# Where a graph layer sums its nodes: TensorE products of each block, or nine wide GpSimd passes and one product at the end of group 0

**Trace summary.** One profiled execution on the slowest core, in us unless ns is written; L12 is line 12 of the kernel. 1 busy time (PEld: TensorE's weight loads), 2 busy tenths in 40 slices (PEclk: granted clock), 3 DMA queues, 4 the chain that ended last, 5 costly groups with the idle time before them and its releaser, 6 DMA issues.

```text
span 379.1 us, 7902 instructions
## 1 busy us (share of the span) xinstructions
PE 371.9 (98%) x3021; PEld 286.5 (76%) x3021; DVE 230.2 (61%) x741; ACT 193.6 (51%) x423; POOL 53.1 (14%) x97
## 2 busy tenths in 40 slices
PE   5999999999999999999999999999999999999997
PEld 5988999888888888888888888885445555454566
DVE  5999999998778778778778768757101210110111
ACT  2999895677687686686686686642201000000000
POOL 3921000032030030010120120110310000000000
PEclk9999999999999999999999999999999999999999
DMA  7799999919999679302977964000899950000000
GB/s 249 64 99 146 119 161 109 109 11 194 110 108 109 68 76 107 38 0 22 90 63 70 89 61 50 0 0 0 83 110 106 128 103 0 28 29 0 29 28 29
DMA packets 9664, 28.39 MB, mean 75 GB/s; under 512 B 1448, under 2 KB 2216, under 8 KB 9512
## 3 DMA queue, kind: packets, MB, share of 16 engines
q0 software_dynamic: 5760, 20.97, 54.9%
q1 hardware_dynamic: 3592, 7.03, 5.5%
q10 hardware_dynamic: 288, 0.07, 0.1%
HBM read 88.87 MB, written 2.12 MB: 240 GB/s over the span
## 4 chain that ended last, share of the span: by engine, by line
PE 92%; ACT 4%; DVE 1%; DMA 1%; issue 0%; SPq 0%; DVEq 0%
PE aux L1077 29%; PE acc L990 29%; PE aux L993 26%; PE acc L1060 2%; ACT XAB L460 2%; PE acc L998 2%; PE acc L996 1%; ACT M L402 1%; DMA x<-x_dram 1%; PE aux L919 1%; PE acc L885 1%; ACT key L428 1%; PE acc L878 1%; DVE XAB L637 0%; PE aux L910 0%
## 5 line engine op out<-in xcount | busy, mean ns | idle before, releaser
L990 PE MATMUL acc<-XAB,pos 128*128 128x258 f16 x992 | 219.6, 273 | 0.1
L993 PE MATMUL aux<-XAB,neg 128*128 128x258 f16 x896 | 197.7, 272 | 0.0
L428 ACT ACTIVATE key<-s_row,bsj 128x512 fp8e4<-128x512 f32 x191 | 123.1, 720 | 29.4 <-DVE neg L666 29.1
L990 PEld LDWEIGHTS acc<-XAB,pos 128*128 128x128 fp8e4 x992 | 96.1, 97 | 13.7 <-issue 1.2
L993 PEld LDWEIGHTS aux<-XAB,neg 128*128 128x128 fp8e4 x896 | 87.1, 97 | 11.4
L1077 PE MATMUL aux<-M,h 128*128 128x512 fp8e4 x384 | 83.9, 379 | 0.0
L1077 PEld LDWEIGHTS aux<-M,h 128*128 128x128 f16 x384 | 37.6, 98 | 44.0
L850 DVE TENSOR_TENSOR tt<-acc,b 128x128 f32<-128x128 f32 x31 | 6.9, 282 | 92.3 <-PE acc L1060 92.3
L659 DVE TENSOR_TENSOR pos<-M,key 128x512 uint32<-128x512 uint32 x64 | 44.1, 689 | 23.7 <-PE aux L993 18.0
L525 ACT ACTIVATE uT<-aux 128x512 f32<-128x512 f32 (+2 forms) x9 | 4.9, 550 | 102.9 <-PE aux L1077 95.6
L666 DVE TENSOR_TENSOR neg<-M,pos 128x512 uint32<-128x512 uint32 x64 | 44.3, 692 | 2.1
(11 more groups left out here) (117 smaller groups left out, 287.5 us busy)
## 6 DMA issues: line engine op xcount, KB each, us to landing
M<-adj_dram POOLq DMA_DIRECT2D x32, 512.0 KB, 15.1
XAB<-adj_dram POOLq DMA_DIRECT2D x8, 512.0 KB, 19.8
x<-x_dram SPq DMA_DIRECT2D x8, 256.0 KB, 4.6
out_dram<-x SPq DMA_DIRECT2D x7, 256.0 KB, 2.0
s_row<-s_dram SPq DMA_DIRECT2D x1, 1280.0 KB, 7.4
M<-s_dram SPq DMA_DIRECT2D x1, 768.0 KB, 10.9
s_row<-s_dram SPq DMA_DIRECT2D x1, 512.0 KB, 10.6
out_dram<-x SPq DMA_DIRECT2D x1, 192.0 KB, 2.4
```

The costliest lines, as they stand in the source:

```text
L428: last = a(key[:, o + k * IG:o + (k + 1) * IG].bitcast(F8), s_row[:, g * IG:(g + 1) * IG], ACT.Relu, bias=bsj[:, j:j + 1], scale=BIG, satu ...
L990: mm(acc[b][:, 0:2 * W], dp, XA[:, j, :, :].rearrange("p k w -> p (k w)"), start=first, stop=end, skip_group_check=True)
L993: last = mm(aux[b][:, 0:2 * W], dn, XB[:, j, :, :].rearrange("p k w -> p (k w)"), start=first, stop=end, skip_group_check=True)
```

**Starting point.**

| what | value |
|---|---|
| median of 3 runs | 383.18 us |
| profiled execution | 380.96 us, its span 379.1 us |
| TensorE (PE) busy | 371.9 us, 98% of the span |
| VectorE (DVE) busy | 230.2 us, 61% |
| ScalarE (ACT) busy | 193.6 us, 51% |
| GpSimd (POOL) busy | 53.1 us, 14% |
| share of PE in the chain that ended last | 92% |
| window 12 to 23 us: PE, DVE, ACT busy | 10.93, 10.17, 10.82 of 11.00 us |
| window 33 to 57 us: PE, DVE, ACT busy | 24.00, 23.76, 21.86 of 24.00 us |
| window 80 to 379 us: PE, DVE busy | 296.76, 157.28 of 299.00 us |
| granted TensorE clock in every window | 1.00 |

**Computes.**

```python
h = jnp.maximum(_layernorm(x, axis=-1), 0.0)          # x: 4096 x 128
# first layer (attention), a row of att without any neighbour gives the mean of all h W^T
h = h @ W.T
e = leaky_relu((h @ a1)[:, None] + (h @ a2)[None, :], 0.2)
att = softmax(where(adj > 0, e, -9e15), axis=1)       # 4096 x 4096
x = x + att @ h
# second layer
h = jnp.maximum(_layernorm(x, axis=-1), 0.0)
x = x + relu((adj * adj) @ h @ W1 + b1)
```

**Patch.** GpSimd multiplies the nodes of groups 3 to 7 with their 1/deviation, a group (4 blocks, 128x512) in one pass, and adds the groups up in `nodes`: nine passes, laid between its loads of the adjacency of group 1. TensorE's 20 products at the start go; in their places stand 12 and 4 products of ones with ones, whose result nobody reads. After group 0's last chunk TensorE multiplies the four blocks of `nodes` with ones, and VectorE adds nsum to that from PSUM, at the place where it added nsum to sumT, ahead of its instructions for group 1; its copy of aux[3] to sumT goes. TensorE turns group 4 of the nodes ahead of chunk 0 and no longer after it, and VectorE's copy of the turned nodes stands ahead of the keys of a chunk and no longer after its low parts.

```diff
--- before.py
+++ after.py
@@ -71,7 +71,6 @@
 HB = NJ // XH
 NT = 3
 KACT = 3
-SUMS = (16, 24, NJ)
 LATE = (NJ - NT * NB) // 4
 AHEAD = 3
 BIG = 2.0 ** 90
@@ -169,6 +168,7 @@
         hT = work[:, 0:HELD * IG]
         products = work[:, HELD * IG:HELD * IG + QB * F]
         rs_row = hc[:, 0:NT * IG]
+        nodes = products[:, 0:IG]
 
 
         acc = [ps(f"acc{b}") for b in range(NB)]
@@ -206,7 +206,8 @@
 
         xab_high, xab_made = sems("xab_high xab_made")
 
-        nodes_summed, sum_here, lone_summed, lone_made = sems("nodes_summed sum_here lone_summed lone_made")
+        nodes_summed, columns_summed, sum_here, lone_summed, lone_made = sems(
+            "nodes_summed columns_summed sum_here lone_summed lone_made")
 
         e_steps, e_made = sems("e_steps e_made")
 
@@ -367,7 +368,26 @@
             pool.wait_ge(less_max, 1)
             pool.wait_ge(si_made, 2)
             e_args(0, early)
-            load_adj(1, range(NLD))
+
+            def sum_nodes(g):
+                to = tt if g > NT else nodes
+                p.tensor_tensor(to[:, :].rearrange("p (b f) -> p b f", f=F),
+                                hc[:, g * IG:(g + 1) * IG].rearrange("p (b f) -> p b f", f=F),
+                                rs[:, g * NB:(g + 1) * NB].unsqueeze(2).to_broadcast([P, NB, F]),
+                                ALU.mult).then_inc(nodes_summed, 1)
+                if g > NT:
+                    pool.wait_ge(nodes_summed, 2 * (g - NT))
+                    p.tensor_tensor(nodes[:, :], nodes[:, :], tt[:, :], ALU.add).then_inc(nodes_summed, 1)
+
+            pool.wait_ge(hc_made, NG - NT)
+            pool.wait_ge(scores_made, NG - NT)
+            pool.wait_ge(smax_spread, 1)
+            sum_nodes(NT)
+            for q in range(NLD):
+                load_adj(1, (q,))
+                if q:
+                    pool.wait_ge(nodes_summed, 2 * q + 1)
+                sum_nodes(NT + 1 + q)
             load_adj(2, range(NLD))
             deviations(0)
             pool.wait_ge(si_late, 1)
@@ -757,8 +777,6 @@
             low_of_f(0)
             split_neg(0, 0, 0)
             low_of_f(1)
-            dve.wait_ge(nodes_summed, 1)
-            dv.tensor_copy(sumT[:, :], aux[3][:, 0:P]).then_inc(sum_here, 1)
             keys(0, 1, 1, n=KACT - 1)
             split_pos(0, 1, 1)
             low_of_f(2)
@@ -766,11 +784,11 @@
             low_of_f(3)
             dv.transpose(rs_squares[:, :], rs[:, :]).then_inc(rs_squared, 1)
             for c in range(2, NCH):
+                if c + 2 < NG:
+                    turned_x(c + 2)
                 keys(0, c, c)
                 low_of_f(2 * c)
                 low_of_f(2 * c + 1)
-                if c + 2 < NG:
-                    turned_x(c + 2)
                 split(0, c, c, False)
             dve.wait_ge(row_here, 16)
             keys(1, 0, NCH)
@@ -778,8 +796,8 @@
             dv.tensor_tensor_reduce(out=rs_row[:, :], in0=hT[:, 0:NT * IG], in1=rs_row[:, :], scale=1.0, scalar=0.0,
                                     op0=ALU.mult, op1=ALU.add, accum_out=nsum[:, 0:1]).then_inc(nodes_scaled, 1)
             dve.wait_ge(nodes_scaled, 1)
-            dve.wait_ge(sum_here, 1)
-            dv.tensor_scalar(sumT[:, :], sumT[:, :], nsum[:, 0:1], None, ALU.add).then_inc(sum_here, 1)
+            dve.wait_ge(columns_summed, 1)
+            dv.tensor_scalar(sumT[:, :], aux[3][:, F:2 * F], nsum[:, 0:1], None, ALU.add).then_inc(sum_here, 1)
 
             def group(g, late=False):
                 t = g * NCH
@@ -864,12 +882,9 @@
             banks_due = pe.alloc_register("banks_due")
             pe.reg_mov(banks_due, 1)
 
-            def sum_nodes(lo, hi):
-                for j in range(lo, hi):
-                    last = mm(aux[3][:, 0:P], hc[:, j * F:(j + 1) * F], rs[:, j:j + 1].to_broadcast([P, P]),
-                              start=(j == NT * NB), stop=(j == NJ - 1), skip_group_check=True)
-                if hi == NJ:
-                    last.then_inc(nodes_summed, 1)
+            def busy(n):
+                for _ in range(n):
+                    mm(aux[3][:, 0:P], ones[:, :], ones[:, :], start=True, stop=True, skip_group_check=True)
 
             def turn_whole_x(g):
                 pe.wait_ge(x_here[g], 16)
@@ -901,9 +916,7 @@
                 pe.wait_ge(hc_made, g + 1 - NT)
                 if g == AHEAD:
                     pe.wait_ge(first_here, 1)
-                elif g == AHEAD + 1:
-                    pe.wait_ge(sum_here, 1)
-                else:
+                elif g > AHEAD + 1:
                     pe.wait_ge(ht_by_dve, g - AHEAD - 1)
                 for b in range(NB):
                     j = g * NB + b
@@ -947,25 +960,20 @@
             nc.tensor.transpose(acc[3][0:NB, 0:P], s_cols[:, 0:NB], ident[:, :]).then_inc(si_turned, 1)
             pe.wait_ge(ht_by_act, 3)
             cols(2)
-            pe.wait_ge(hc_made, 1)
-            pe.wait_ge(x_devs, 2)
-            sum_nodes(NT * NB, SUMS[0])
             pe.wait_ge(s_turned_made, 1)
             first_row()
             project_x(1)
-            pe.wait_ge(x_devs, 3)
-            pe.wait_ge(hc_made, 3)
-            sum_nodes(SUMS[0], SUMS[1])
+            busy(12)
 
             pe.wait_ge(smax_made, 1)
             mm(aux[2][:, 0:P], ones[:, :], tt[:, 0:P], start=True, stop=True,
                skip_group_check=True).then_inc(smax_spread, 1)
-            pe.wait_ge(hc_made, NG - NT)
-            pe.wait_ge(x_devs, XQ)
-            sum_nodes(SUMS[1], SUMS[2])
+            busy(4)
             pe.wait_ge(less_max, 1)
             project_x(2)
+            pe.wait_ge(hc_made, NG - NT)
             turn_x(AHEAD)
+            turn_x(AHEAD + 1)
 
             def chunk(g, c, t):
                 early = isinstance(t, int) and t < NCH
@@ -1023,7 +1031,6 @@
                     last.then_inc(block_summed, 1)
 
             parted_chunk(0)
-            turn_x(AHEAD + 1)
             pe.wait_ge(ht_by_act, NT + 1)
             project_x(AHEAD)
             for c in range(1, NCH):
@@ -1036,7 +1043,12 @@
                 if c + AHEAD < NG:
                     pe.wait_ge(ht_by_dve, c)
                     project_x(c + AHEAD)
-            pe.wait_ge(sum_here, 2)
+            pe.wait_ge(nodes_summed, 2 * (NG - NT) - 1)
+            for b in range(NB):
+                last = mm(aux[3][:, F:2 * F], nodes[:, b * F:(b + 1) * F], ones[:, :], start=(b == 0),
+                          stop=(b == NB - 1), skip_group_check=True)
+            last.then_inc(columns_summed, 1)
+            pe.wait_ge(sum_here, 1)
             mm(aux[3][:, 0:F], sumT[:, :], w0t[:, :], start=True, stop=True,
                skip_group_check=True).then_inc(lone_summed, 1)
             for c in range(NCH):
```

**Predicted.** The prediction took TensorE to bound the kernel and summed 383.18 - 0.15 (start) + 3.35 (end of group 0) + 0.2 (GpSimd's passes slowing VectorE) = 386.6 us, range 384.6 to 388.4.

**After the run.** Slower: a run takes 3.9% more time than it did.

The changed kernel takes 397.38 us, the median of 4 runs (394.76, 397.17, 397.58, 399.65), against 383.15 us before (also four runs by now: 381.47, 383.12, 383.18, 383.21): a ratio of 1.0386, 95% interval 1.0349 to 1.0423, so 14.2 us slower. The profiled execution took 394.76 us with a span of 392.9 us, 13.8 us over the span before.

A forecast was written before the change was run, and what follows sets the result against it.

The forecast's parts named there:

- TensorE bounds the kernel, and what it loses in groups 0 and 1 reaches the end: Whole kernel: TensorE is busy 98% of the span and hardly waits from 33 us, so delays in group 0 or 1 reach the end.
- Little is gained at the start, since VectorE's split of chunk 2 sets it and not TensorE's freed records: Start of group 0: about 1 us of TensorE freed, but chunk 2 waits for VectorE's split; 0.1 to 0.2 us gained.
- GpSimd's passes fit in its waits and may slow VectorE by 0.2 us: Before 34 us: GpSimd's passes fit in its waits, such as 5.61 us, but may slow VectorE a little, 0.2 us lost.
- VectorE's wait for the columns holds up group 1 by 3.3 to 3.4 us: End of group 0: VectorE's nsum addition waits for TensorE's eight column records, so group 1 starts 3.3 to 3.4 us later.

**Why the prediction was wrong.**

The main cause of the outcome: **GpSimd's passes over SBUF slow VectorE's instructions on SBUF in a stretch of group 0 where VectorE sets the pace.** With the nine passes alone added to the kernel before, their result unused, it took 388.55 us instead of 382.34; with the whole change but the passes it took 386.81 us and its chunk 2 started at 34.16 us, as before (34.26), and not at 42.55 us. The medians are 14.2 us apart; the profiled spans are 13.8 us apart, and these divide into 8.3 us for this collision, 3.9 us at the end of group 0 and 1.6 us for TensorE's halved clock behind that. The other three executions of the changed kernel took 2.4 to 4.9 us more than the profiled one, at mean clocks of 0.991, 0.983 and 0.978 against its 0.987; where they lost that, no trace shows.

- **TensorE bounds the kernel, and what it loses in groups 0 and 1 reaches the end: right.** The 8.3 us of delay at chunk 2 stand unchanged at the end of group 0, and the 13.8 us at the end of the execution are the 12.2 us by which group 1 started later plus the 1.6 us of slow clock.
- **Little is gained at the start, since VectorE's split of chunk 2 sets it and not TensorE's freed records: right while the clock is full.** Without the passes chunk 2 started at 34.16 us and not at 34.26; 0.1 to 0.2 us had been forecast, but single executions already differ by more ahead of this stretch (0.8 us between two profiled kernels that are alike up to there), so that this gain is not shown. Left out was the hole of about 0.5 us that the freed records leave at 14 to 15 us: in the kernel without passes and without VectorE's wait for the columns TensorE's clock fell behind it, which cost 3.1 us in the profiled execution. In the changed kernel's own profile it stayed at 1.00 there.
- **GpSimd's passes fit in its waits and may slow VectorE by 0.2 us: the step that failed.** They do fit: nine passes of 1.0 to 1.6 us, done by 39 us, with the columns needed at 68. But I looked at whether GpSimd has time, and not at what VectorE does in that time. Eight low parts (VectorE's f16 remainders of the projected nodes, written to XAB) with both inputs in SBUF took 8.0 us for 2.4, one split 2.13 us for 0.68, two keys 1.94 us for 0.87, and chunk 2 came 8.3 us late: the term was too small by a factor of forty. No row of the kernel before has a GpSimd pass of this width beside VectorE, so the rows could not give the price; then the range had to be wide on this side, and its upper end was 388.4 us.
- **VectorE's wait for the columns holds up group 1 by 3.3 to 3.4 us: the mechanism right, the size a little low.** The wait cost 3.0 us and the eight records 0.9 us, 3.9 us together: with the wait TensorE went 4.20 us from its first column record to group 1, without it 1.16 us, and before 0.28 us. Most of the half microsecond missing is group 1's start before, which was 59.90 us and not 60.06, and the 0.26 us from the end of VectorE's read of bank 0 (63.47 us without the passes) to TensorE's first record of group 1 (63.73 us), which I left out.
- **Not in the sum: TensorE's clock.** After two holes of 0.52 and 2.08 us the granted clock was 0.72 from 70 to 76 us in the profiled execution, and TensorE's first 3.4 us of group 1 ran at records 0.21 us apart for 0.11, which cost 1.6 us. Behind the same two holes the clock stayed at 1.00 in the profiled execution without the passes, and fell in two more profiled kernels with the passes (0.50 from 70 to 72 us in one, 0.59 from 74 to 76 us in the other); why the passes should make this difference is not shown. The larger hole of 5.99 us was followed by 0.50 from 32 to 36 us, the lower of its two levels, 1.2 of 2.4 GHz; that one cost little, because VectorE's split of chunk 2, ready at 42.3 us, was as late as TensorE, which began chunk 2 at 42.55 us.

The collision is one of operands, and not of the engines' being busy together. In the changed kernel four low parts whose first input lies in PSUM took 1.12 us beside the eighth pass, as they did before, and ScalarE's instructions kept their durations beside the passes (eight high parts 2.45 us, as before). When the second set of four low parts of chunk 0 was made to take its first input from PSUM too, with all passes in place, it fell from 5.97 to 1.12 us in the middle of a pass, and the kernel took 391.88 us; in the same run two keys and a split, which read and write only SBUF, took 2.07 us for 0.87 and 1.54 us for 0.68, so that only part of the 8.3 us came back: chunk 2 started 3.1 us sooner. The Trainium skill, "SBUF — State Buffer", section "Who interferes with whom", says that a VectorE instruction with two inputs in SBUF contends with a GpSimd instruction that reads SBUF, through an interface that the two share, while one with at most one input there (and outside VectorE's faster two-port modes) does not. The runs agree: 5.97 us against 1.12 us for the two kinds of one instruction, and in the changed kernel a copy from PSUM took 0.65 us beside the ninth pass, 0.68 before. By that rule the low parts of chunk 0 and the splits were due to collide with the passes; the prediction counted 0.2 us for all of it. The keys, with one tensor as input, are slowed too; the same section counts their kind of instruction among those that can run in a two-port mode, and no run here shows in which mode they ran.

By the medians the passes alone cost 6.2 us and the change without the passes 4.5 us, together 10.7 of the 14.2. Of the 3.5 us that are missing, as an estimate from the profiled executions, 1.6 is the slow clock at group 1, which the profiled execution without passes did not have, and 0.7 is a collision that was smaller with the passes alone (chunk 2 late by 7.6 us, not 8.3). The rest, about 1 us, comes at least in part of setting medians beside single executions: by the profiled spans the passes alone cost 7.5 us and not 6.2, and two executions of the kernel without passes lie 5 us apart. It is not explained further.

**What to carry to other kernels.**

An idle engine is free only if its work does not meet, in memory, the engine that sets the pace: before elementwise passes go to GpSimd, list what VectorE runs in that time and where its operands lie, and put the passes beside instructions that read PSUM, or where VectorE has slack. Neither placing was run here: GpSimd was idle for most of the time from 39 us to 68 us, when the columns were needed, but what later passes would have cost is not known. A value that VectorE needs only for something late should be awaited late: a wait for TensorE placed ahead of the next group's keys and split held up all of them (3.0 us). It was only left out here, with the columns, and not moved. Where rows give no price for a collision, the range has to say so.

**What the runs showed of the hardware.**

A pass of 128x512 f32 on GpSimd takes 1.04 to 1.06 us (a product with a broadcast factor) or 1.26 to 1.62 us (a sum of two tiles), each beside VectorE's work. A low part with both inputs in SBUF, 0.35 us before, grew to 1.24 us (median of eight) and at most 1.75 us beside such passes, and a split from 0.68 to 2.13 us. Splits beside passes became longer by 0.8 to 1.5 us and single keys by up to 1.1 us, in all about the length of one pass or less. So in these runs the price went by the number of VectorE's instructions on SBUF and not by their length: four low parts of 0.35 us each lost 4.8 us, more than one split of 0.68 us (1.5 us).

A hole of half a microsecond can be enough to lower TensorE's clock, but need not be. With 0.49 us idle at 15 us, seven of ten executions of the changed kernel without passes and without VectorE's wait for the columns ran at a mean clock of 0.991 to 0.995 and about 3.5 us longer; the one of them that was profiled had 0.50 from 16 to 22 us. With four products of ones in the hole none of ten did. In the profiles of the whole changed kernel and of the one without passes the clock stayed at 1.00 behind the same hole. The same products made little difference to the whole changed kernel: 396.51 us against 397.38 us.
